# A two-layer transformer kernel: compact triangular inverse, norms by column groups, attention products per head, and a routing selection in two halves

**Trace summary.** One profiled execution on the slowest core, in us unless ns is written; L12 is line 12 of the kernel. 1 busy time (PEld: TensorE's weight loads), 2 busy tenths in 40 slices (PEclk: granted clock), 3 DMA queues, 4 the chain that ended last, 5 costly groups with the idle time before them and its releaser, 6 DMA issues. The chain is left out here.

```text
span 2537.6 us, 74658 instructions
## 1 busy us (share of the span) xinstructions
PE 2257.4 (89%) x29284; PEld 1641.5 (65%) x29284; DVE 2048.3 (81%) x4031; ACT 1300.6 (51%) x2575; POOL 1421.2 (56%) x2577
## 2 busy tenths in 40 slices
PE   5989943889999999999999999999999999999987
PEld 3777731566666666666666666666666666667766
DVE  5534477888889888988898898889998899898884
ACT  2121212756565656565656465656565666566542
POOL 0100000676577657766776677757775777577762
PEclk9666866999999999999999999999999999999997
DMA  3000001211111111111111111111111111111100
GB/s 112 22 1 1 17 0 34 73 53 33 45 46 46 43 47 46 46 37 45 45 46 33 49 45 46 37 53 46 46 37 53 46 45 37 49 46 49 34 12 6
DMA packets 61353, 102.06 MB, mean 40 GB/s; under 512 B 8957, under 2 KB 35517, under 8 KB 60862
## 3 DMA queue, kind: packets, MB, share of 16 engines
q1 hardware_dynamic: 60302, 94.93, 12.3%
q0 software_dynamic: 704, 2.37, 0.4%
HBM read 94.90 MB, written 2.36 MB: 38 GB/s over the span
## 5 line engine op out<-in xcount | busy, mean ns | idle before, releaser
L603 PEld LDWEIGHTS ps<-work 64*64 64x64 f32 x10240 | 347.7, 135 | 131.1 <-DVE work L1261 89.8
L603 PE MATMUL ps<-work 64*64 64x64 f32 x10240 | 382.8, 222 | 49.4 <-DVE work L1261 48.9
L1771 POOL TENSOR_TENSOR work<-work 128x120 f32<-128x120 f32 (+14 forms) x960 | 376.0, 392 | 75.2
L1769 POOL TENSOR_TENSOR work<-work 128x120 f32<-128x120 f32 (+14 forms) x960 | 333.9, 348 | 75.3
L1398 ACT ACTIVATE work<-ps 128x512 f32<-128x512 f32 x200 | 119.3, 597 | 390.3 <-PE ps L812 390.3
L1784 POOL TENSOR_TENSOR work<-work 128x512 f32<-128x512 f32 x176 | 236.5, 1344 | 124.6 <-DVE work L1359 124.6
L1730 POOL TENSOR_TENSOR work<-work 128x512 f32<-128x512 f32 x64 | 67.1, 1049 | 373.0 <-PE ps L728 373.0
L812 PE MATMUL ps<-xnT,wt 128*128 128x512 f32 x400 | 218.1, 627 | 10.8 <-DVE work L1355 10.8
L802 PE MATMUL ps<-work,wt 128*128 128x512 f32 x400 | 208.6, 603 | 7.4 <-POOL work L1784 6.9
L815 PE MATMUL ps<-xnT,wt 128*128 128x512 f32 x400 | 205.5, 595 | 0.0
L1400 ACT ACTIVATE work<-work,cst 128x512 f32<-128x512 f32 (+3 forms) x248 | 176.5, 712 | 8.1
(11 more groups left out here) (232 smaller groups left out, 5308.5 us busy)
## 6 DMA issues: line engine op xcount, KB each, us to landing
wt<-in_w_mix SPq DMA_DIRECT2D x200, 192.0 KB, 2.4
work<-cw_park SPq DMA_DIRECT2D x64, 256.0 KB, 3.3
work<-cw_park SPq DMA_DIRECT2D x32, 224.0 KB, 3.3
work<-cw_park SPq DMA_DIRECT2D x32, 192.0 KB, 3.1
work<-cw_park SPq DMA_DIRECT2D x32, 160.0 KB, 2.8
work<-cw_park SPq DMA_DIRECT2D x32, 128.0 KB, 2.9
work<-cw_park SPq DMA_DIRECT2D x32, 96.0 KB, 2.8
xres<-in_x SPq DMA_DIRECT2D x4, 512.0 KB, 7.6
```

Of the source, the lines that this page charges most:

```text
L603: ins = pe.matmul(out[q, h * 64:(h + 1) * 64], lhs[q, h, :], rhs[q, h, :], start=True, stop=True)
L1769: own.inc(pool.tensor_tensor(prod[:, :, 0:k, :], bc(Lsub[:, :, j + 1:16, j], 3, 4), bc(X16[:, :, j, :], 2, k), ALU.mult))
L1771: ins = pool.tensor_tensor(X16[:, :, j + 1:16, :], X16[:, :, j + 1:16, :], prod[:, :, 0:k, :], ALU.subtract)
```

**Timings so far.**

| | before |
|---|---|
| median time | 2535.31 us |
| the profiled execution's own time | 2540.3 us |
| its span | 2537.6 us |
| PE / PE weight load busy | 89% / 65% |
| DVE busy | 81% |
| POOL busy | 56% |
| ACT busy | 51% |
| DMA, mean share of 16 engines | about 1 tenth |

**Computes.**

```python
xn = _layernorm(x)
x = x + _L0_attn_ref(xn, ...) + _L0_ffn_ref(xn, ...)
xn = _layernorm(x)
x = x + _L1_attn_ref(xn, ...) + _L1_ffn_ref(xn, ...)
# L0_attn: 16 heads of 8, blocks of 64; every block of queries runs over the blocks of keys
...
# L0_ffn: one of 8 experts for each batch row, chosen by the mean token, 128 -> 512 -> 128
...
# L1_attn: 16 heads of 64, chunks of 64 tokens, a state S of 64 x 64 for each head
Q, K = (_l2n(Q), _l2n(K))
...
def step(S, t):
    k_t, v_t, a_t, b_t = t
    S = S * a_t[:, :, None]
    kTS = jnp.einsum('bd,bde->be', k_t, S)
    S = S + (b_t * k_t)[:, :, None] * (v_t - kTS)[:, None, :]
    return (S, None)
...
# L1_ffn: 4 of 16 experts for each token (2 of 4 groups first), I = 176, and two shared ones
top2, _ = jax.lax.top_k(grp, 2)
group_scores = top2.sum(-1)
_, gidx = jax.lax.top_k(group_scores, TG)
...
_, topk_idx = jax.lax.top_k(tmp, K)
```

**Patch.**

- In the inverse, T and U are kept as 32-column blocks (`Tc`, `Uc`) instead of 64-column block-diagonal ones. The same number of products is issued; each moves 32 columns instead of 64, and three of the five load 32x32 weights instead of 64x64. `tsub` and `usub` get half the columns. The expanded U (`uex`), the split of T (`tcm`) and the last subtraction (`usub2`) are on ACT; one of two POOL masks is gone; `gx` goes from DVE to POOL.
- Sums of squares: four products with 32-column weights and 256 moving columns, each into its own column group, then a copy on ACT and two transposes (`sst`), instead of 16-record products with 2 columns each.
- `tw` writes alternate heads to alternate halves of the partitions, and its copy `y` is two instructions. The Newton steps of `nn` and `onn` are shortened.
- Layer 0's values products go head by head (64 columns of weights, 18 moving) instead of head pair by head pair (128, 36); the result is read out in one instruction instead of two. The projections are issued earlier.
- The logits go batch row by batch row into layer 0's feed-forward, and the selection runs in two halves, the first before the last row is normalised; the top four come from the eight-largest instruction, not from 16x16 comparisons.
- All four lists of segments are new.

```diff
-    parts["two"] = (c[:, None] == np.arange(2)[None, :])
+    parts["two"] = (c[:, None] == np.arange(32)[None, :])
...
 PE_SLOT = (
-    ("k", 2), ("su0", 6), ("au", 2), ("ws1", 6), ("p32u", 5), ("mix8", 2), ("lo", 0), ("p32t", 5), ("op", 9), ("bg", -1), ("mix", 0), ("ss", 3),
-    ("ot", 8), ("oa", 6), ("tw1", 6), ("ob", 6), ("p64", 5), ("la", 3), ("su1", 6), ("q", 1), ("p64u", 5), ("v", 4), ("ws0", 5), ("mix", 2),
-    ("ketr", 4), ("tw0", 5), ("cum", 2), ("mix", 1), ("p32", 4),
+    ("p32t", 6), ("mix", 1), ("p64", 6), ("au", 3), ("oa", 7), ("tw1", 7), ("k", 2), ("p32u", 6), ("ob", 7), ("su1", 7), ("ketr", 5), ("p64u", 6),
+    ("ws0", 6), ("bg", -1), ("mix", 1), ("tw0", 6), ("ss", 4), ("v", 4), ("la", 4), ("su0", 6), ("q", 2), ("lo", -1), ("mix", -4), ("op", 9),
+    ("ws1", 6), ("sst", 4), ("p32", 5), ("mix8", 7), ("cum", 3), ("ot", 8),
 )
 DVE_SLOT = (
-    ("mix", 5), ("sadd0", 8), ("tr", 6), ("gx", 5), ("usub", 7), ("km", 5), ("mix8", 4), ("r1", 8), ("tsub", 7), ("qp", 5), ("opa", 11), ("kp", 5),
-    ("bgx", 1), ("vn", 7), ("sg1", 8), ("nx", 5), ("onn", 9), ("mix", 2), ("clip", 4), ("on", 9), ("nn", 5), ("mk", 5), ("sadd1", 8), ("ytc", 6),
-    ("usub2", 7), ("r0", 7), ("vb", 6), ("sg0", 7), ("mix", 3), ("cv", -1), ("kec", 6), ("orr", 8), ("dcp", 5),
+    ("sadd0", 6), ("ytc", 5), ("onn", 7), ("cv", -3), ("opa", 9), ("mix8", 7), ("nx", 4), ("uct", 5), ("mix", 0), ("r1", 6), ("on", 7), ("tsub", 5),
+    ("nn", 4), ("cvm", -2), ("sg1", 6), ("mix", 1), ("dcp", 4), ("tr", 4), ("usub", 5), ("kp", 3), ("sadd1", 6), ("qp", 3), ("km", 3), ("kec", 4),
+    ("r0", 5), ("bgx", -2), ("vn", 4), ("orr", 6), ("sg0", 5), ("clip", 2), ("mix", -5), ("vb", 3), ("mk", 3),
 )
 ACT_SLOT = (
-    ("oc", 10), ("pm2", 9), ("csA", 2), ("osq", 10), ("qe", 5), ("mix", 6), ("um0", 8), ("dc", 7), ("bgs", 3), ("y0", 9), ("mix", 5), ("ep", 6),
-    ("em", 6), ("pm1", 8), ("ke_", 5), ("lge", 5), ("sq", 6), ("loA", 3), ("onl", 10), ("mix8", 5), ("mix", 3), ("lgl", 5), ("ote", 11), ("y1", 9),
-    ("nl", 6),
+    ("y1", 5), ("sq", 2), ("ke_", 0), ("oc", 5), ("lgl", 1), ("uex", 4), ("usub2", 4), ("osq", 5), ("mix", -6), ("y0", 4), ("ssc", 2), ("csA", -3),
+    ("onl", 5), ("mix8", 5), ("qe", 0), ("loA", -3), ("tcm", 3), ("mix", -1), ("pm1", 3), ("nl", 2), ("bgs", -3), ("ep", 1), ("em", 1), ("ote", 6),
+    ("mix", -2), ("pm2", 3), ("dc", 2), ("lge", 0),
 )
 POOL_SLOT = (
-    ("cm", 1), ("lc", 0), ("mix", -2), ("kex", 0), ("k0", 0), ("mix8", -2), ("mix", -1), ("el", 0), ("mix", -4), ("v2", 1),
+    ("mix", -10), ("cm", -1), ("kex", -2), ("mix", -6), ("k0", -2), ("mix8", 1), ("lc", -2), ("gx", -3), ("mix", -5), ("v2", -1), ("el", -2),
 )
...
             pe.wait_ge(s["e_p"], 8 * (b + 1))
-        if hp >= 4:
-            pe.wait_ge(s["o_all"], 16 * b + 2 * (hp - 4) + 2)
+        i = 8 * b + hp
+        if i >= 2:
+            pe.wait_ge(s["o_all"], i - 1)
+        if hp == 5:
+            pe.wait_ge(s["sq_a"], min(b + 3, B))
         for kt in range(TT):
-            ins = pe.matmul(bank(hp % 4)[:, kt * 36:(kt + 1) * 36], m.pT[:, kt, hp * P:(hp + 1) * P], m.Vbd[:, kt, hp, :, :].rearrange("p k x -> p (k x)"),
-                            start=True, stop=True)
+            for z in range(2):
+                ins = pe.matmul(bank(3 * (hp % 2))[64 * z:64 * z + 64, kt * 18:kt * 18 + 18], m.pT[:, kt, hp * P + 64 * z:hp * P + 64 * z + 64], m.Vbd[:, kt, hp, :, 9 * z:9 * z + 9],
+                                start=True, stop=True)
         ins.then_inc(s["p_pv"], 1)
...
+    def logits(b):
+        pe.wait_ge(s["n_xnT"], 2 * (B + b) + 2)
+        if b == 0:
+            pe.wait_ge(s["ld_1"], 16 * m.n_ld1)
+        for t in range(TT):
+            ins = pe.matmul(bank(6)[:, t * 16:(t + 1) * 16], xT(m, b, t * P, P), m.w_gate, start=True, stop=True)
+        ins.then_inc(s["p_lg"], 1)
...
+    def spread_weights(z):
+        pe.wait_ge(s["cmb"], z + 1)
+        for g in range(4 * z, 4 * z + 4):
+            if g >= 2:
+                pe.wait_ge(s["cwT"], g - 1)
+            for q in range(4):
+                ins = pe.transpose(bank(g % 2)[0:16, q * P:(q + 1) * P], m.cmb[:, 4 * g + q, :], ident)
+            ins.then_inc(s["p_cwT"], 1)
+
+    spread_weights(0)
+    logits(B - 1)
+    spread_weights(1)
...
     def each(out, lhs, rhs):
         for h in range(HH):
             for q in each_chunk:
-                ins = pe.matmul(out[q, h * 64:(h + 1) * 64], lhs[q, h, :], rhs[q, h, :], start=True, stop=True)
+                ins = pe.matmul(out[q, h * 32:(h + 1) * 32], lhs[q, h, :], rhs[q, h, :], start=True, stop=True)
         return ins
...
-            for hp in range(HPH):
-                ins = pe.matmul(out[:, 8 * a + 2 * hp:8 * a + 2 * hp + 2], m.sq[:, u % R_SQ, a, hp * P:(hp + 1) * P], C("two"), start=True, stop=True)
+            for y in range(2):
+                k = 32 * (2 * a + y)
+                ins = pe.matmul(out[k:k + 32, 0:2 * P], C("two"), m.sq[:, u % R_SQ, a, 2 * y * P:(2 * y + 2) * P], start=True, stop=True)
         ins.then_inc(s["p_ss"], 1)
+
+    def sst(u):
+        out = turn("sst", u)
+        pe.wait_ge(s["ssc"], u + 1)
+        for z in range(2):
+            ins = pe.transpose(out[:, z * P:(z + 1) * P], m.ssT[:, z * P:(z + 1) * P], ident)
+        ins.then_inc(s["p_sst"], 1)
...
     def p32(u):
         out = turn("p32", u)
-        pe.wait_ge(s["cm"], 2 * u + 1)
-        pe.wait_ge(s["um0"], u + 1)
-        each(out, m.Cm[:, u % R_CM, 0], m.Tm[:, u % R_TM]).then_inc(s["p_1"], 1)
+        pe.wait_ge(s["cm"], u + 1)
+        pe.wait_ge(s["tcm"], u + 1)
+        each(out, m.Cm[:, u % R_CM], m.Tc[:, u % R_TC]).then_inc(s["p_1"], 1)
 
     def p32t(u):
         out = turn("p32t", u)
         pe.wait_ge(s["pm1"], u + 1)
-        each(out, m.Um[:, u % R_UM], m.Pm).then_inc(s["p_2"], 1)
+        pe.wait_ge(s["uc"], u + 1)
+        for h in range(HH):
+            for lo_ in low_rows:
+                ins = pe.matmul(out[lo_, h * 32:(h + 1) * 32], m.Uc[lo_, u % R_UC, h, :], m.Pm[lo_, h, 0:32], start=True, stop=True)
+        ins.then_inc(s["p_2"], 1)
 
     def p32u(u):
         out = turn("p32u", u)
         pe.wait_ge(s["pm1"], u + 1)
-        each(out, m.Pm, m.Um[:, u % R_UM]).then_inc(s["p_3"], 1)
+        pe.wait_ge(s["uc"], u + 1)
+        each(out, m.Pm, m.Uc[:, u % R_UC]).then_inc(s["p_3"], 1)
 
     def p64(u):
         out = turn("p64", u)
-        pe.wait_ge(s["cm"], 2 * u + 2)
+        pe.wait_ge(s["lc"], u + 1)
         pe.wait_ge(s["tsub"], u + 1)
-        each(out, m.Cm[:, u % R_CM, 1], m.Tm[:, u % R_TM]).then_inc(s["p_4"], 1)
+        for h in range(HH):
+            for lo_, hi_ in zip(low_rows, high_rows):
+                ins = pe.matmul(out[hi_, h * 32:(h + 1) * 32], m.Lc[lo_, u % R_LC, h, 32:64], m.Tc[lo_, u % R_TC, h, :], start=True, stop=True)
+        ins.then_inc(s["p_4"], 1)
 
     def p64u(u):
         out = turn("p64u", u)
         pe.wait_ge(s["pm2"], u + 1)
         pe.wait_ge(s["usub"], u + 1)
-        each(out, m.Pm, m.Um[:, u % R_UM]).then_inc(s["p_5"], 1)
...
-            ins = pe.matmul(out[q, h * 64:(h + 1) * 64], m.Um[q, u % R_UM, h, :], h8(m.V[:, u % R_V, :])[q, h, :], start=True, stop=True)
+            to = each_chunk[(c + h) % 2]
+            ins = pe.matmul(out[to, h * 64:(h + 1) * 64], m.Um[q, u % R_UM, h, :], h8(m.V[:, u % R_V, :])[q, h, :], start=True, stop=True)
         ins.then_inc(s[f"p_tw{c}"], 1)
...
-        for z in range(2):
-            rows = slice(64 * z, 64 * z + 64)
-            dve.tensor_copy(m.Oall[rows, b, hp, :, :], bank(hp % 4)[rows, 0:288].rearrange("p (j s x) -> p j s x", s=2, x=9)[:, :, z, :]).then_inc(s["o_all"], 1)
+        dve.tensor_copy(m.Oall[:, b, hp, :, :], bank(3 * (hp % 2))[:, 0:144].rearrange("p (j x) -> p j x", x=9)).then_inc(s["o_all"], 1)
...
+    def gate(z):
+        n0 = z * NT // 2
+        half = lambda v: v[:, n0:n0 + NT // 2]
+        flat = lambda v: v.rearrange("p n e -> p (n e)")
+        scores, sfc, ra, rb, cmb, gs, g2 = (half(v) for v in (m.scores, m.sfc, m.ra, m.rb, m.cmb, m.gs, m.g2))
+        dve.wait_ge(s["lg_e"], 2 * z + 2)
...
+        for n in range(n0, n0 + NT // 2):
+            own.inc(dve.max(m.top8[:, n, :], m.ra[:, n, :]))
+        own.wait()
+        fourth, above, seen, quota = bc(half(m.top8)[:, :, K1 - 1], 2, E1), half(m.rank_a), half(m.seen), half(m.quota)
+        own.inc(dve.tensor_tensor(rb, ra, fourth, ALU.is_equal))
+        own.inc(dve.tensor_tensor(above, ra, fourth, ALU.is_gt))
+        own.wait()
+        own.inc(dve.tensor_tensor_scan(flat(seen), flat(half(m.restart)), flat(rb), 0.0, ALU.mult, ALU.add))
+        own.inc(dve.tensor_reduce(quota, above, AX, ALU.add))
+        own.wait()
+        own.inc(dve.tensor_scalar(quota, quota, -1.0, K1 + 0.5, ALU.mult, ALU.add))
+        own.wait()
+        own.inc(dve.tensor_tensor(seen, seen, bc(quota, 2, E1), ALU.is_lt))
+        own.wait()
+        own.inc(dve.tensor_tensor(rb, rb, seen, ALU.mult))
+        own.wait()
```

(170 more changed lines are left out.)

287 lines of the change are left out of this document (138 added, 149 removed), and 4 rows, old and new, of the table SEMAPHORES.

**Outcome.** The kernel now needs 1.9% more time.

The changed kernel takes 2581.57 us (median of 4 runs, 2580.27 to 2585.83) against 2534.45 us before. The ratio is 1.0188, 95% interval 1.0165 to 1.0211: slower by 47 us. The forecast was 2320 us.

What follows compares the result with a forecast made beforehand. The prediction took TensorE to bound the main stage: 2.8 us a unit times 64, 180 us, counted as 160, plus 45 us for the selection and 10 us for the attention, 215 us in all, giving 2320 us, range 2240 to 2410.

Steps and rivals of the forecast that it cites:

- TensorE binds, so what leaves it counts 64 times.: Main stage, some 2000 of 2535 us: TensorE busy 469.6 of 500 us, 16 units of 31.2 us, so savings there count 64 times.
- new stalls: Main stage: expected to eat some of the 180 us summed saving, so that 160 us was counted.
- The inverse, 2.1 us a unit less, by half the moving columns and smaller loads.: Main stage, TensorE: 35 to 40% of the inverse's 5.8 us a unit gone, 2.1 us.
- TensorE's wait inside the inverse: Main stage: TensorE's wait for the last subtraction, 0.75 us a unit, may shorten by 0.3 us.
- The sums of squares, 0.4 us a unit less.: Main stage, TensorE: 1.8 us a unit becomes perhaps 1.4 us with eight 256-column records and the transposes, saving 0.4 us.
- VectorE stops being a rival.: Main stage: VectorE, busy 443.2 of 500 us, loses some 5 us a unit and stops being a near rival.
- The strongest way to the other side: Inverse: 32-column products no cheaper, sums of squares dearer, ScalarE waits stall TensorE 4 us a unit: 2735 us; slower given 0.04.
- The attention, 10 us less.: Layer-0 attention: same multiplications in twice as many instructions with smaller loads, saving 10 us.
- The selection, 45 us less.: Before the main stage: of a 62.0 us wait, five 8.7 us passes vanish and half the rest moves ahead, saving 45 us.

**Why the prediction was wrong.**

The main cause: the changed kernel is paced by a closed loop over two engines, not by TensorE. A unit is 128 tokens x 8 heads, 64 of them in all. In each, GpSimd's segment `v2` writes V2, a scaled copy of the values, into its only buffer. It waits for the TensorE product `ob` of the unit before, which comes shortly after `oa`, the product that reads V2. Behind `v2`, in the same in-order list, come the elimination of 13.6 us (the innermost step of the triangular inverse) and then the product of an expert-mixture step; TensorE's in-order list waits for that at the mixture's down product (the last matmul of a mixture step), and `ob` ends 17.6 us of TensorE work later. 16.3 us on GpSimd and 17.6 us on TensorE make 33.9 us a unit, against 31.2 us before. With a second buffer for V2, and one small tensor moved to make room, the kernel took 2380 us instead of 2582 us. A second buffer for another tensor, Lc, with the same tensor moved, left it at 2572 us, and the second V2 buffer in the kernel before changed nothing (ratio 1.0001, 0.9982 to 1.002).

Point by point:

- **"TensorE binds, so what leaves it counts 64 times."** This is the step that failed. It was true of the kernel before (busy 469.6 of 500 us) and carried over to a kernel whose four lists were all new. I gave new stalls 20 us; TensorE's idle time in the main stage grew by 154 us (153.6 to 307.9), and its busy time fell by only 11 us (1954.6 to 1943.6), since it ran at a granted clock of 0.89 instead of 0.98. With the second V2 buffer the same 26896 records took 1844.5 us at 0.94, and the idle time was 206.7 us: the loop cost about 100 us in waits and 100 us in slower work. The test I left out was to lay the new lists side by side: which segment waits for a single buffer, what long work stands behind it on that engine, and which segment of the other engine needs that.
- **The inverse, 2.1 us a unit less, by half the moving columns and smaller loads.** The direction was right, the size was off, and half of the mechanism with it. Before: 92.1 us for 2496 records of 64x64 weights and 64 columns, 36.9 ns each. With the second V2 buffer, at nearly the full clock: 38.1 us for 1056 records of 64x64 weights and 32 columns, 36.1 ns each; and 35.3 us for 1592 records with 32x32 weights, 22.2 ns. So halving the moving columns gave next to nothing; nearly all the gain is in the three products with smaller weights. A unit's 160 records went from 5.9 to 4.4 us: 1.5 us. TensorE's wait inside the inverse, 12.1 us in 500 before, of which I counted 0.3 us a unit as saved, was 0.0: 0.75 us a unit. The Trainium skill, "TensorEngine Tiling (Array Packing)", section "Instruction Overhead", says that a small moving size costs as much as 60 columns do. The trace agrees for the 64x64 weights (36.9 and 36.1 ns); that sentence does not give the 22.2 ns of the 32x32 ones.
- **The sums of squares, 0.4 us a unit less.** They went from 29.5 to 18.2 us in 500 us with two buffers for V2 (10.2 for the products, 8.0 for the transposes), or 1.8 to 1.1 us a unit: 0.7 us. Products and sums together give 2.2 us a unit, near the forecast 2.5. All of TensorE's busy time in the main stage fell by 110 us in that run, 1.7 us a unit, at a clock still below that of the kernel before (0.94 against 0.98).
- **VectorE stops being a rival.** Right: 443 to 361 us busy in 500, or 27.7 to 24.5 us a unit, 3.2 us and not 5. What that was worth no run shows, since VectorE alone did not set the pace.
- **The strongest way to the other side**, 2735 us, given a chance of 0.04: waits of 4 us a unit inside the inverse on ScalarE. The size came near (3.8 us a unit at the down product), by luck, since the cause was GpSimd's list. TensorE's waits for ScalarE inside the inverse were 2.6 us in 500.
- **The attention, 10 us less.** It was 69 us (215 to 146), of which the values products gave 60 (first number behind the bar: busy us):

```profile
L506 PE MATMUL ps<-work 128*128 128x36 f32 x512 | 97.8, 371 | 4.0 <-ACT work L1437 4.0
```

```profile
L521 PE MATMUL ps<-work 128*64 128x18 f32 x1024 | 37.8, 223 | 3.8 <-issue 3.6 <-ACT work L1498 0.2
```

  That is 191 ns a record, and then 37 ns. I had taken "same multiplications, more instructions" as nearly no gain. At the full clock a head pair went from 16 records of 122 ns (1.95 us) to 32 of 32 ns (1.0 us); over all 32 pairs that is some 30 us. The other half is left to the granted clock of the stage, 0.66 before and 0.80 after. How much of that rise the change brings is open: the same attention code had 0.92 in the execution profiled with the second V2 buffer, and the main stage began 13.5 us earlier there.
- **The selection, 45 us less.** The feed-forward and the selection together are 29 us shorter (166.4 to 137.5). The wide passes of 8.7 us are gone (16 eight-largest instructions take 1.3 us) and so is the wait of 62.0 us. But VectorE does the last norm only after the first half, and the second half still stands alone between that norm and the main stage: TensorE waits 24.7 us for the norm, 16.0 us for the second half and 7.0 us for a weight of the mixture.

The lower clock was a consequence. After the wait of 3.7 us at the down product the granted clock was 0.53 for the next 6.1 us, nearly all of it at the 1.2 GHz level, and then 1.00; the down product took 2.08 us there, and 1.02 us where nothing was waited for. Columns: stretch, length, busy time of TensorE, its weight loads, VectorE, ScalarE and GpSimd, granted clock, DMA share, GB/s:

```profile
1724.90:1731.00 6.10, 6.01 (x46) 4.30 (x46) 4.74 (x13) 2.08 (x4) 2.11 (x3) 0.53 0.23 75
1731.00:1742.00 11.00, 11.00 (x212) 7.78 (x212) 8.76 (x17) 8.01 (x18) 5.65 (x7) 1.00 0.14 45
```
With the second V2 buffer the clock in the middle of the run went from 0.90 back to 0.97 though the compact products were the same. The Trainium skill, "TensorE: Matmul & The Clock Gate", section "HAM oscillation — how this bites in real kernels", describes a loop of this kind, there one that waits for DMA once a turn and begins every turn at the lower clock. The trace agrees with its 0.53 behind the wait.

What stays open: even with the second V2 buffer the main stage takes 2051 us (319.0 to 2370.1), 57 us less than before and not 160. TensorE's busy time fell by 110 us, but its idle time was still 53 us above that before, with 33.8 us in 500 at the down product. In that run the chain closes after 30.7 us through `lc`, which waits for the inverse's product `p64`. A second buffer for Lc, which removes this wait, gave nothing more (2380.0 us); its chain closes after 30.3 us through the same elimination, by way of the sums of squares and the mixture's steps on VectorE. That this last one sets the time was read from the chain and not tried. Nor was the cheapest cure tried, `v2` waiting for `oa` instead of `ob`.

**What to carry to other kernels.**

When engines run fixed in-order lists, a loop through an engine that is far from full can set the pace: GpSimd was busy 313 of 500 us here. Look for a segment that waits for a single buffer with long work right behind it, follow the chain of waits through both engines until it closes, and add up its one turn. Compare that with the busy time of the bottleneck engine a step (33.9 against 29.6 us here); a step takes at least the larger. Look, too, whether the wait is for the real last reader of the buffer or for something later. Cutting the longest loop gains only as far as the next one: 33.9, then 30.7, then 30.3 us a turn here. And before moving such a segment, ask both who it waits for and who waits for it: a second buffer gained 201 us here, while running the elimination ahead of `v2`, meant to cut the same loop, lost 249 us.

**What the hardware showed that I had not expected.**

- Products with 64x64 weights cost nearly the same with 64 and with 32 moving columns (36.9 and 36.1 ns a record, busy time by count); with 32x32 weights and 32 columns 22.2 ns.
- TensorE can be busy without a gap and stay at half its clock. In the kernel before, in the layer-0 attention between 200 and 215 us, it was busy for all 15 us at granted clock 0.50, 1.2 GHz, most of it in values products of 36 columns. In the kernel after, with the same products by heads, a like stretch shows 0.76; they ran at 0.50 in part of it, too (64 records in 3.61 us from 162.8 us). Columns as above:

```profile
200.00:215.00 15.00, 15.00 (x79) 13.31 (x77) 6.81 (x14) 0.00 (x0) 0.00 (x0) 0.50 0.00 0
```

```profile
150.00:170.00 20.00, 18.81 (x326) 14.24 (x318) 10.03 (x21) 1.03 (x1) 0.00 (x0) 0.76 0.01 2
```

- At one and the same granted clock, 1.00, a head pair's values products, 16 records with 128x128 weights and 36 columns, took 1.95 us (122 ns a record); two head pairs by heads, 64 records with 128x64 weights and 18 columns in alternate halves of the array, took 2.05 us (32 ns a record). At granted clock 0.50 the first form took 3.63 us.

```profile
191.40 1.95 PE L506 MATMUL ps<-work 128*128 128x36 f32 x16 [1.24 <-ACT work L1437]
...
219.31 3.63 PE L506 MATMUL ps<-work 128*128 128x36 f32 x16
```

```profile
154.22 2.05 PE L521 MATMUL ps<-work 128*64 128x18 f32 x64
```
